# RoPE's rotated halves by partition-swapping DMAs, with bulk loads moved to ScalarE's queue, in a two-layer transformer kernel

## The edit

Q and K are projected once, for two pairs of heads at a time into the two halves of `pQ`. VectorE writes the sin product (with the sign in the sin table) and the cos product as separate tensors; four DMAs from SyncE's queue swap the quarters of the partitions of the sin product; GpSimd adds. The second layout of K is made by two DMAs that swap the halves of the partitions of `krope`, in place of ScalarE's four copies. The big weights (`bulk`) and the empty rows are issued from ScalarE's queue at points of its order, Wq is loaded and split in two parts, the local V projection computes only every other group of 16 columns for each half of the partitions, and all the orders are new. SyncE's and the other engines' loops over batches are fully unrolled.

```diff
-    c[:, C_COS + N:C_COS + 2 * N] = np.sin(freq)
+    second = np.arange(P)[:, None] % DH >= DH // 2
+    c[:, C_COS + N:C_COS + 2 * N] = np.where(second, -np.sin(freq), np.sin(freq))
...
 PE_ORDER = """
-    V.0' Peven.0' Q.4' S.2' Podd.0' Q.5' O.0' Peven.1' w.0' w.1' S.3' Podd.1' f_xdT.0'' w.2' Q.6' f_F.0'' w.3'
...
-    O.5' t_OL.0'' w.9' Peven.6' K.1 t_oLT.0'' Podd.6' t_Y3.0'' Peven.7' Q.0 Podd.7' O.6' Q.1 t_x3T.0'' S.0 O.7'
-    t_LG.0'' Q.2 f_Wo.0' f_Wo.1' S.1 Q.3 t_pos.0''
+    Podd.1' f_xdT.0'' X.0 f_F.0'' w.0' O.1' w.1' Peven.2' S.4' Podd.2' t_x2T.0'' w.2' O.2' Peven.3' w.3' S.5'
+    Podd.3' t_QK.0'' w.4' Peven.4' O.3' t_V.0'' S.6' Podd.4' t_SL.1'' O.4' t_SL.0'' Peven.5' w.5' t_Gp.0'' S.7'
+    t_SG.0'' Podd.5' w.6' K.0 t_PL.0'' O.5' t_OL.0'' Peven.6' Q.0 w.7' t_oLT.0'' w.8' w.9' Podd.6' t_Y3.0''
+    Peven.7' Q.1 Podd.7' O.6' t_x3T.0'' O.7' t_LG.0'' S.0 f_Wo.0' f_Wo.1' S.1 Q.2 V.0 Peven.0 t_pos.0'' S.2 Podd.0
+    Q.3 O.0 Peven.1 S.3
...
+SP_ORDER = """
+    qx.1' xres.0'' qx.2' qx.3' kx.0 xin.0 qx.0 kswap.0
...
+            def swap_quarters(dst, src, done):
+                for lo in range(0, P, DH):
+                    for half in range(2):
+                        to, fro = lo + half * DH // 2, lo + (1 - half) * DH // 2
+                        sp.dma_start(dst[to:to + DH // 2], src[fro:fro + DH // 2]).then_inc(done, 16)
...
+                if kind == "kx":
+                    sp.wait_ge(ks_ready, n(b, 1, 1))
...
+                    swap_quarters(kx, ks, kx_ready)
+                if kind == "kswap":
+                    sp.wait_ge(krope_ready, n(b, 1, 1))
...
+                    for half in range(2):
+                        to, fro = half * DH, (1 - half) * DH
+                        sp.dma_start(kswap[to:to + DH, b % 2], krope[fro:fro + DH, b % 2]).then_inc(kswap_ready[b % 2], 16)
+                if kind == "qx":
+                    sp.wait_ge(qs_ready, n(b, PAIRS // 2, c + 1))
...
+                    swap_quarters(qx[:, c % 2], qs[:, c % 2], qx_ready[c % 2])
...
+                    g.tensor_tensor(qrope[:, c % 2], qc[:, c % 2], qx[:, c % 2], ALU.add).then_inc(qrope_ready, 1)
...
-                    at = slice(c * P, (c + 1) * P)
-                    for r in range(2):
-                        last = split_mm(pQ[:, r, :], wq_hi[:, r, at], wq_lo[:, r, at], xT_hi[:], xT_lo[:])
+                        pe.wait_ge(qrt_ready, n(b, PAIRS // 2, c))
+                    for j in range(2):
+                        at = slice((2 * c + j) * P, (2 * c + j + 1) * P)
+                        last = split_mm(pQ[:, j, :], wq_hi[:, at], wq_lo[:, at], xT_hi[:], xT_lo[:])
                     last.then_inc(Qp_ready, 1)
...
                     if c == 0:
-                        pe.wait_ge(kd_ready, n(b, 4, 4))
+                        pe.wait_ge(krope_ready, n(b, 1, 1))
+                        pe.wait_ge(kswap_ready[b % 2], n(b // 2, 32, 32))
...
-                            last = mm(T0[half * SEG:(half + 1) * SEG, g * D:(g + 1) * D], aT[:, g * SEG:(g + 1) * SEG],
-                                      wT[:, WVL, :], start=True, stop=True)
+                            last = mm(every_other(T0[half * SEG:(half + 1) * SEG, g * D:(g + 1) * D], half),
+                                      aT[:, g * SEG:(g + 1) * SEG], every_other(wT[:, WVL, :], half), start=True, stop=True)
...
+                if kind == "bulk" and first(b):
+                    s.dma_start(*bulk[c]).then_inc(bulk_loads, 16)
+                if kind == "empty" and first(b):
...
+                    s.dma_start(rows_by_expert[c * REGION:(c + 1) * REGION, :].rearrange("(a p) r -> p a r", p=P),
+                                empty[:].unsqueeze(1).to_broadcast([P, REGION // P, ROW])).then_inc(emptied, 16)
...
-                if kind == "kd":
...
-                    for o in range(2):
-                        for half in range(2):
-                            s.activation(kh[half * DH:(half + 1) * DH, :, o, :], krope[o * DH:(o + 1) * DH, :, :],
-                                         ACT.Copy).then_inc(kd_ready, 1)
...
-                    v.tensor_tensor(qrt[:, c % 2, :], pQ[:].rearrange("p a c -> p (a c)"), cossin, ALU.mult).then_inc(qrt_ready, 1)
+                    v.tensor_tensor(qs[:, c % 2], pQ[:], sin, ALU.mult).then_inc(qs_ready, 1)
+                    v.tensor_tensor(qc[:, c % 2], pQ[:], cos, ALU.mult).then_inc(qrt_ready, 1)
```

More of the change, by code:

```diff
@@ L124 @@
[L124 to L128, removed]
@@ new lines @@
+    t_SL.0'' O.2' Peven.4' t_Gp.0'' S.6' t_SG.0'' Podd.4' t_PL.0'' O.3' t_OL.0'' Peven.5' t_oLT.0'' S.7' t_Y3.0''
+    Podd.5' O.4' Peven.6' t_x3T.0'' Podd.6' t_LG.0'' O.5' Peven.7' t_pos.0'' Podd.7' O.6' O.7' f_Wo.0' f_Wo.1'
+    z_e.0' z_e.1' z_e.2' z_e.3' z_T.0' z_e.4' z_T.1' z_up.0' z_T.2' z_up.1' f_xdT.0' z_T.3' z_hT.0' f_F.0' z_up.2'
+    z_T.4' z_down.0' z_up.3' t_x2T.0' z_hT.1' z_T.5' t_QK.0' z_up.4' z_e.5' t_V.0' z_down.1' t_SL.1' t_SL.0'
+    z_hT.2' z_e.6' z_T.6' t_Gp.0' z_up.5' t_SG.0' z_hT.3' z_down.2' t_PL.0' z_up.6' z_hT.4' t_OL.0' z_T.7'
@@ new lines @@
+    exp.10' exp.11' empty.7'' PTeven.4' oT.3' w.10' empty.0' PTodd.4' exp.12' exp.13' oT.4' w.4' bulk.1 wq.1
+    t_expL.1'' PTeven.5' w.5' t_expL.0'' t_expG.0'' empty.1' bulk.2 PTodd.5' t_pLT.0'' t_pLT1.0'' bulk.3 w.11'
+    bulk.4 w.6' w.12' exp.14' exp.15' bulk.5 PTeven.6' w.7' empty.2' t_oLTsb.0'' t_oGT.0'' w.8' bulk.6 PTodd.6'
+    w.13' oT.5' PTeven.7' w.9' PTodd.7' oT.6' t_x3Tsb.0'' oT.7' empty.3' exp.0 exp.1 bulk.7 t_lexp.0'' empty.4'
+    exp.2 exp.3 Vsb.0 PTeven.0 PTodd.0 exp.4 empty.5' exp.5 oT.0 PTeven.1 PTodd.1 f_xdTsb.0' exp.6 exp.7 PTeven.2
@@ L140 @@
+    oT.1 empty.6'
 """
 ACT_TAIL = """
[L142 to L146, removed]
@@ new lines @@
+    oT.2' t_expG.0'' PTodd.4' t_pLT.0'' t_pLT1.0'' exp.12' oT.3' exp.13' PTeven.5' t_oLTsb.0'' t_oGT.0'' exp.14'
+    PTodd.5' exp.15' PTeven.6' oT.4' t_x3Tsb.0'' PTodd.6' t_lexp.0'' PTeven.7' oT.5' PTodd.7' oT.6' oT.7' z_hi.0'
+    z_hi.1' z_hi.2' z_relu.0' f_xdTsb.0' z_hi.3' z_relu.1' z_hTs.0' z_hi.4' z_relu.2' empty.7'' t_x2Tsb.0' t_qL.0'
+    z_relu.3' z_hTs.1' z_hi.5' z_hTs.2' t_expL.1' z_relu.4' t_expL.0' z_hi.6' z_relu.5' z_hTs.3' t_expG.0'
+    t_pLT.0' t_pLT1.0' z_hTs.4' z_relu.6' z_hi.7' t_oLTsb.0' t_oGT.0' z_hTs.5' z_hi.8' z_hTs.6' z_relu.7' z_hi.9'
@@ new lines @@
+    max.13' t_softG.0'' t_oL.0'' rsums.6' max.14' max.15' t_stats.2'' rsums.7' t_norm.2'' t_route.0'' t_route.1''
+    t_slot.0'' z_table.0' f_stats.0' f_norm.0' f_quant.0' z_lo.0' f_quant.1' z_lo.1' f_quant.2' z_lo.2' z_lo.3'
+    f_stats.1' f_norm.1' z_lo.4' z_stats.0' t_means.0' t_kL.0' t_vL.0' z_norm.0' z_lo.5' t_sL.1' t_sL.0' t_G.0'
+    z_stats.1' t_sG.0' z_lo.6' z_norm.1' z_stats.2' t_softG.0' t_oL.0' z_lo.7' z_norm.2' z_stats.3' z_lo.8'
+    z_norm.3' t_stats.2' z_stats.4' t_norm.2' z_lo.9' z_norm.4' z_stats.5' t_x3lo.0' t_route.0' t_route.1'
@@ L178 @@
+    z_out.0' z_rstd.2' z_out.1' f_norm.1' z_rstd.3' t_stats.2' z_rstd.4' z_out.2' z_rstd.5' z_out.3' z_out.4'
+    z_rstd.6' z_out.5' z_rstd.7' z_out.6' z_rstd.8' z_out.7' z_rstd.9' z_out.8' z_out.9' z_rstd.10' z_out.10'
     t_stats.3'
+"""
+SP_ORDER = """
+    qx.1' xres.0'' qx.2' qx.3' kx.0 xin.0 qx.0 kswap.0
+"""
+SP_TAIL = """
+    xres.0'' xres.0' qx.1' qx.2' qx.3' brows.0'
 """
@@ L222, in two_layers @@
         cossin = cst[:, C_COS:C_COS + 2 * N]
+        cos, sin = (cst[:, C_COS + k * N:C_COS + (k + 1) * N].unsqueeze(1).to_broadcast([P, 2, N]) for k in range(2))
         ident = cst[:, C_ID:C_ID + P]
@@ L238, in two_layers @@
         wq = sb("wq", [P, HEADS * DH])
-        wq_hi, wq_lo = (sb(f"wq_{part}", [P, 2, HEADS * DH], F32R) for part in ("hi", "lo"))
+        wq_hi, wq_lo = (sb(f"wq_{part}", [P, HEADS * DH], F32R) for part in ("hi", "lo"))
         wkv_hi, wkv_lo = (sb(f"wkv_{part}", [P, 2 * KVH * DH], F32R) for part in ("hi", "lo"))
-        wkrot_hi, wkrot_lo = (sb(f"wkrot_{part}", [P, KVH * DH], F32R) for part in ("hi", "lo"))
         wkv = sb("wkv", [P, 2 * KVH * DH])
@@ L280, in two_layers @@
         V = sb("V", [P, TT, KVH * DH])
[L281 to L286, removed]
+        ks = sb("ks", [P, 2, N])
+        kc = sb("kc", [P, 2, N])
+        kx = sb("kx", [P, 2, N])
+        kropes = sb("kropes", [P, 2, 2, 2, N])
+        krope, kswap = kropes[:, 0], kropes[:, 1]
+        qs = sb("qs", [P, 2, 2, N])
+        qc = sb("qc", [P, 2, 2, N])
+        qx = sb("qx", [P, 2, 2, N])
+        qrope = sb("qrope", [P, 2, 2, N])
         negmax = sb("negmax", [P, 2, 2 * TT])
@@ L400, in two_layers @@
         kv_loads = sem("kv_loads")
+        q_first = sem("q_first")
         q_loads = sem("q_loads")
@@ L403, in two_layers @@
         loads = sem("loads")
+        bulk_loads = sem("bulk_loads")
         consts_ready = sem("consts_ready")
@@ L425, in two_layers @@
         Kp_ready = sem("Kp_ready")
+        ks_ready = sem("ks_ready")
         krt_ready = sem("krt_ready")
+        kx_ready = sem("kx_ready")
         krope_ready = sem("krope_ready")
-        kd_ready = sem("kd_ready")
```

(177 more changed lines are left out.)

121 lines of the change are left out of this document (52 added, 69 removed).

## The program it belongs to

```python
# x: 8 batches x 256 tokens x 128; 16 query heads, 4 KV heads of 64
q = (x @ Wq) -> 16 heads;  k, v = (x @ Wkv) -> 4 heads each
q = q * cos + rotate_half(q) * sin        # rotate_half(x) = concat(-x2, x1)
k = k * cos + rotate_half(k) * sin
attn = softmax(q @ k.T * SCALE);  x = layernorm(x + (attn @ v) @ Wo + bo)
x = layernorm(x + quantised(x) @ quantised(weight).T + bias)   # blocks of 32, fp6 grid
# local attention in segments of 64 (8 heads of 16) + global attention of segment means (4 heads)
x = layernorm(x + local_mha(x) + repeat(global_mha(means(x))))
# mixture of 8 experts, top 1: relu(x @ W1[e] + b1[e]) @ W2[e] + b2[e], times the gate
x = layernorm(x + moe(x))
```

## Baseline

| what | value |
|---|---|
| median of 3 runs | 491.81 us (491.34 to 492.68) |
| profiled execution | 492.58 us, span of its core 490.8 us |
| PE / PEld busy | 449.8 us (92%) / 343.8 us (70%) |
| DVE busy | 345.3 us (70%) |
| ACT busy | 303.6 us (62%) |
| POOL busy | 274.3 us (56%) |
| DMA | 19.28 MB; HBM read 8.67 MB, written 10.63 MB |
| chain of waits | PE 67%, issue 11%, DVE 9%, POOL 7%, ACT 3%, DMA 1% |
| TensorE busy in the first 25 us | 10.87 us |

### Profiler output for the unedited kernel

One profiled execution on the slowest core, in us unless ns is written; L12 is line 12 of the kernel. 1 busy time (PEld: TensorE's weight loads), 2 busy tenths in 40 slices (PEclk: granted clock), 3 DMA queues, 4 the chain that ended last, 5 costly groups with the idle time before them and its releaser, 6 DMA issues.

```text
span 490.8 us, 11474 instructions
## 1 busy us (share of the span) xinstructions
PE 449.8 (92%) x3563; PEld 343.8 (70%) x3563; DVE 345.3 (70%) x971; ACT 303.6 (62%) x913; POOL 274.3 (56%) x282
## 2 busy tenths in 40 slices
PE   1799899999999999999999999999999998699995
PEld 0576576687667776787768776877677665578993
DVE  2346798766986697759875887588758866577753
ACT  3368857775777577756776577757765675145431
POOL 3254746664675467446744674467545664232775
PEclk9999999999999999999999999999999999899999
DMA  7599700000000000000000000000000000220010
GB/s 224 195 280 256 158 23 1 2 1 23 2 13 1 23 1 10 1 22 1 6 6 22 0 0 11 22 0 0 12 11 3 2 14 12 51 68 20 25 32 22
DMA packets 31284, 19.28 MB, mean 39 GB/s; under 512 B 3093, under 2 KB 29758, under 8 KB 31244
## 3 DMA queue, kind: packets, MB, share of 16 engines
q1 hardware_dynamic: 30092, 16.94, 13.9%
q0 software_dynamic: 1152, 1.87, 1.2%
HBM read 8.67 MB, written 10.63 MB: 39 GB/s over the span
## 4 chain that ended last, share of the span: by engine, by line
PE 67%; issue 11%; DVE 9%; POOL 7%; ACT 3%; DMA 1%; SPq 0%; POOLq 0%; DVEq 0%; ACTq 0%
PE pS L867 12%; PE pP L881 10%; PE pO L895 10%; PE f_bank L910 5%; PE pQ L796 4%; PE pT L950 3%; PE pQ L798 3%; PE pQ L797 3%; POOL out L748 3%; ACT probs L1193 2%; PE pT L938 2%; POOL probs L710 1%; PE pT L981 1%; PE pT L972 1%; PE pT L791 1%
## 5 line engine op out<-in xcount | busy, mean ns | idle before, releaser
L710 POOL TENSOR_TENSOR probs<-probs,rsums 128x1024 f32<-128x1024 f32 x64 | 121.5, 1898 | 100.2 <-DVE rsums L1469 100.1
L1193 ACT ACTIVATE probs<-pS,negmax 128x256 f32<-128x256 f32 x256 | 117.8, 478 | 35.6 <-DVE negmax L1462 35.4
L1201 ACT ACTIVATE probsT<-pP 128x512 f32<-128x512 f32 x128 | 76.8, 600 | 51.1 <-PE pP L881 50.1
L1462 DVE TENSOR_REDUCE negmax<-pS 128x2 f32<-128x512 f32 x128 | 81.8, 680 | 22.0 <-PE pS L867 21.5
L881 PE MATMUL pP<-cst,probs 128*128 128x128 f32 x512 | 81.9, 282 | 2.4 <-ACT probsT L1201 1.3
L867 PE MATMUL pS<-kd,qrope 64*128 64x256 f32 x512 | 74.5, 410 | 2.1 <-ACT probs L1193 1.2
L881 PEld LDWEIGHTS pP<-cst,probs 128*128 128x128 f32 x512 | 55.1, 141 | 26.9 <-issue 23.5
L895 PE MATMUL pO<-probsT,V 128*64 128x256 f32 x512 | 69.1, 389 | 4.8 <-ACT probsT L1201 2.8
L705 POOL TENSOR_TENSOR qrope<-qrt 128x256 f32<-128x256 f32 x64 | 47.0, 735 | 22.7 <-DVE qrt L1454 22.7
L867 PEld LDWEIGHTS pS<-kd,qrope 64*128 64x128 f32 x512 | 45.1, 190 | 16.4 <-ACT probs L1193 5.6
L1193 ACT ACTIVATION_READ_ACCUMULATOR probs<-pS,negmax 128x1 f32 x256 | 54.1, 211 | 0.0
(11 more groups left out here) (275 smaller groups left out, 873.8 us busy)
## 6 DMA issues: line engine op xcount, KB each, us to landing
rows_by_expert<-empty SPq DMA_DIRECT2D x8, 990.0 KB, 12.3
x_in<-in_L_attn_x SPq DMA_DIRECT2D x8, 128.0 KB, 2.3
w<-in_L_ffn_W SPq DMA_DIRECT2D x1, 1024.0 KB
x_res<-in_L_attn_x SPq DMA_DIRECT2D x8, 128.0 KB, 2.1
probs<-rows_by_expert SPq DMA_DIRECT2D x15, 66.0 KB, 1.8
wq<-in_L_attn_Wq SPq DMA_DIRECT2D x1, 512.0 KB, 5.3
wo<-in_L_attn_Wo SPq DMA_DIRECT2D x1, 512.0 KB
kd<-rows_by_expert SPq DMA_DIRECT2D x7, 66.0 KB, 1.8
```

The costliest lines, as they stand in the source:

```text
L710: g.tensor_tensor(probs[:, c % 2], probs[:, c % 2], rsums[:, c % 2, :].unsqueeze(2).to_broadcast([P, 2 * TT, N]), ALU.mult).then_inc(probs ...
L1193: s.activation(probs[:, pair % 2, k, :], pS[:, h, t * N:(t + 1) * N], ACT.Exp, bias=negmax[:, pair % 2, k:k + 1], accum_out=psums[:, pair ...
L1201: s.activation(probsT[:, c % 2, h, :], pP[:], ACT.Copy).then_inc((pTeven_ready, pTodd_ready)[h], 1)
L1462: v.tensor_reduce(negmax[:, pair % 2, h * TT:(h + 1) * TT], pS[:, h, :].rearrange("p (t k) -> p t k", k=N), AX.X, ALU.max, negate=True).th ...
```

## Timing with the edit

Change in run time: +1.3%.

The changed kernel takes 499.68 us, median of four runs (494.59 to 501.0), against 491.57 us: a ratio of 1.0132, 95% interval 1.0099 to 1.0166. It is slower by 1.3%, where 432 us were forecast. The profiled execution took 498.46 us with a span of 496.6 us.

What follows compares the result with a forecast made beforehand. TensorE was taken to bound the kernel where the change acts. 491.8 - 77 (removed matmuls) + 16 (idle in turns) + 5 (swap chain) - 4 (Wq in parts) = 432 us, range 418 to 450 us.

Steps and rivals of the forecast that it cites:

- The bottleneck: Steady part: TensorE bounds the kernel, busy 53.87 us of a 55 us window against VectorE's 40.78; a batch turn takes about that long.
- The main term: TensorE's stream: half the Q projections (58.5 us), rotated K (14.4) and local V columns (4.4) go, some 77 us.
- The added idle time of the turns: Batch turns: two engines near their limit give short waits, 2 us more idle on each of eight turns, 16 us.
- VectorE close behind: Batch turn: about 44.4 us of TensorE work against 40.8 us of VectorE work, so short waits will show.
- The start: First batch: the rotation chain VectorE, DMA, GpSimd is not covered, 5 us; about 4 us back for Wq in parts.
- The 4 us back: Wq coming in parts, with no rotated copy to prepare, gives about 4 us back.
- The 5 us: Cost of the swap chain, uncovered in the first batch, with DMA engines full from 25 to 60 us.
- The strongest way to the other side: Swaps exposed in every turn: 13.8 us against 9.6 saved, 4.2 us more per turn, 525 us; slower had chance 0.02.

## Afterwards

### Why the prediction was wrong

**The bottleneck, right only at the surface.** The prediction said that TensorE bounds the kernel where the change acts, and in the kernel before it is busy for 48.75 us of a 49.93 us turn. It also took a window of 55 us, with 53.87 us of TensorE and 40.78 of VectorE, for a turn; a turn is 49.9 us and has 37.3 us of VectorE. With only the doubled projections left out of the kernel before, TensorE's work in a turn fell by 3.1 us and the turn by 1.2 us, so taking work from TensorE shortens a turn by about 1.2 us and no more in that kernel, and the kernel took 484.65 us against 492.5 us. The busy share told that TensorE was full, not how far behind it the next chain stood.

**The main term was mis-sized: 77 us forecast, 28.1 us measured.** The prediction took half of the Q rows' busy time (58.5 us) and the rotated K rows (14.4 us) as time leaving TensorE. Those rows add up pipelined durations: a matmul is listed with 288 to 337 ns on the mean, while the next starts 0.115 to 0.12 us later. The three groups of a projection alternate on the engine, so their busy times lie over one another and can't be added. 240 removed matmuls at that spacing are 27.6 us, and TensorE's busy time fell from 449.8 to 421.7 us. The Trainium skill says the same of such streams in "TensorE: Matmul & The Clock Gate", section "Step-by-step: what each phase is for": the drain of one matmul overlaps the fill of the next, so that the gap between them, not the length of one, is what a stream costs. This case's timeline agrees, with 0.28 us against 0.12 us. The page before held the warning already: its TensorE groups add up to about 620 us, in a span of 490.8 us.

**The added idle time of the turns had the size that was forecast.** The prediction put 2 us of new idle time on each of eight turns, 16 us. From the first to the last output projection, seven turns, TensorE's work fell from 337.7 to 314.6 us and its idle time rose from 11.1 to 26.5 us, so 15.4 us: against 77 us of saved work a small term, against the 23.1 us that were saved here two thirds. With every swap left out of the changed kernel the idle time of these turns was still 22.7 us (335.1 - 312.4). So most of it is not the swaps' doing. It comes with the removed work: with only the doubled projections left out of the kernel before, TensorE's idle time in a turn rose from 1.2 to 3.1 us. The reason given, VectorE close behind, isn't shown; which chain of the other engines holds the turn, no run took apart.

**The start was the step that turned a small gain into a loss.** The prediction put 5 us on swaps in the first batches and 4 us back for Wq in parts, 1 us in all. Measured: the first output projection started 14.4 us later, 81.5 against 67.1 us, with 18.9 us more idle time of TensorE ahead of it. The 4 us back was about right: without swaps the start was 5.5 us shorter than before. The 5 us were 19.9. This is the main cause of the outcome. Without the swaps it started at 61.6 us and the kernel took 473.93 us, a ratio of 0.964 to the kernel before; so the swaps cost 19.9 us in the start and 5.9 us in the seven turns, more than all that the rest of the change gained (19.5 us of span). K's swaps have 11.9 us of the start and Q's 8.0 us by one profiled execution of 485.81 us without Q's swaps; eight of the ten runs of that kernel took 493.4 to 497.0 us, so this division is not settled. The prediction had the DMA's length (2.3 us, from an input load of 128 KB; the swaps' medians over the execution are 2.0 to 2.4 us) but not its conditions: four issues one after another from SyncE's queue, 2.4 to 3.0 us in all in the first batch; for K's first swap small loads ahead of it that kept that queue until 16.4 us though the data were ready at 12.0, and a landing 6.9 us after the last issue, while the DMA engines were full (a share of 1.04 and 1.11 from 18 to 22 us). In the first 60 us K's swap took 5.8 us in the median. With the small loads moved behind the first swaps the first scores came 7.2 us earlier, but the third scores and the first output projection only 1.9 us earlier, and the median was still 498.73 us (493.4 to 501.25). The second Q swap then waited, with the small loads ahead of it and a bulk load of ScalarE's queue beside it; which of the two held it stays open.

**A slower TensorE is a small part of it.** Eight score matmuls take 2.08 us early in the execution and 1.14 us later; before, the short time is seen from 30.6 us on. After, four transposing matmuls at 39.4 us already took the short 0.60 us. Then TensorE stood idle from 40.0 to 42.5 us for a Q swap, the granted clock fell to 0.50, the level of 1.2 GHz (43 to 46 us), the scores at 42.5 us took 2.03 us and the next four transposing matmuls 1.11 us. The same came at 80 us, behind another idle stretch: 0.54 and 0.61 from 80 to 84 us. Before, the granted clock was 1.00 up to 420 us. An estimate from these rows: half the rate for about 3.5 us costs at most 1.8 us, so the two stretches together have at most 3.6 of the 14.4 us. Without any swap one such stretch is left (0.72 from 20 to 26 us) and the one at 80 us is gone. No run changes the clock alone, and this cost is part of that of the swaps above.

**The strongest way to the other side named the right cause with the wrong shape.** It had the swaps exposed in every turn, for 525 us. In the steady turns they were mostly covered, at about 0.8 us a turn; the start was where they were exposed.

In sum, from the spans: 490.8 + 14.4 (start) - 7.7 (turns) - 0.9 (tail) = 496.6 us. Told by TensorE: 28.1 us less work, 33.9 us more idle time.

### What to carry to other kernels

Price removed matmuls by the distance between starts in the timeline, or by the engine's total, never by a group's count times its mean; if the groups of an engine add up to more than the span, they overlap. Before giving a full engine's freed time to the result, ask what chain ends just behind it; a run of the kernel before with only that work left out answers it. When a step on the first batch's path becomes a DMA, read the start on its own: when its data are ready, when its queue is free, what stands ahead of it and moves beside it, and how long the compute engine then stands; a steady median says nothing about it.

### What the runs showed of the hardware that was not expected

- The same projection matmul started 0.21 us after the one before it in the first batch and 0.115 to 0.12 us in the turns, though the profile gives a granted clock of 1.00 in both. 256 columns in 0.213 us are 1.2 per ns, the lower level of 1.2 GHz, and in 0.115 us 2.2 per ns, near the upper one of 2.4 GHz. At 45.6 us of the changed kernel, where the granted clock reads 0.50, the spacing is again 0.21 us, and from 46.2 us, where it reads 0.99, it is 0.12. So in the first batch the spacing of equal matmuls tells more than the granted clock.
- The granted clock does show in the times between runs of one kernel: without Q's swaps it was 0.990 at 485.6 and 485.8 us and 0.981 to 0.982 at 493.4 to 497.0 us. For the changed kernel it was 0.987 at 494.59 us and 0.979 at 500.9 and 501.0 us. It does not order the times of every kernel: with the small loads moved it was 0.983 at 493.4 us, and 0.970 at 498.57 but 0.974 at 501.25 us. Why it differs from run to run stays open.
- A partition-swapping DMA of 64 KB landed in 2.0 to 2.1 us in the median and one of 128 KB in 2.4 us: twice the bytes took at most 0.4 us more, while each issue took 0.6 us, one after another.
